# Schedule, tables and the first node product of a graph network in one block

**Trace summary.** How to read it: one execution, slowest core, us unless ns; L and a number is a source line. 1 busy time by engine, 2 the same in 40 slices (tenths; PEclk the granted TensorE clock), 3 DMA queues, 4 the chain that set the end, 5 groups by cost and what they waited for, 6 DMA issues and landing times. The chain is left out here.

```text
span 6136.3 us, 137016 instructions
## 1 busy us (share of the span) xinstructions
PE 4566.6 (74%) x27964; PEld 3686.4 (60%) x27964; DVE 4155.8 (68%) x15471; ACT 2649.5 (43%) x7433; POOL 4201.2 (68%) x4750
## 2 busy tenths in 40 slices
PE   1788888868888888589999987999999844444443
PEld 0577777767777777467777765666666533333332
DVE  5377777765777777479999984877777644444444
ACT  0266666634666666412222225888888610000003
POOL 1377777745777777377777764777777667777774
PEclk9799999988999999799999998999999965555556
DMA  4487787866777787489999872555555535555552
GB/s 124 127 193 184 183 184 184 183 149 158 185 183 183 184 184 183 136 205 222 215 211 210 209 189 78 159 154 153 154 151 153 153 94 105 106 106 105 106 106 68
DMA packets 1321267, 969.32 MB, mean 158 GB/s; under 512 B 176533, under 2 KB 1250263, under 8 KB 1320901
## 3 DMA queue, kind: packets, MB, share of 16 engines
q1 hardware_dynamic: 747253, 443.66, 27.9%
q0 software_dynamic: 139056, 288.54, 21.8%
q10 hardware_dynamic: 434800, 235.47, 15.6%
HBM read 601.69 MB, written 374.60 MB: 159 GB/s over the span
## 5 line engine op out<-in xcount | busy, mean ns | idle before, releaser
L507 POOL DMA_INDIRECT as_rows<-xl,src x1664 | 1587.7, 954 | 648.4 <-issue 505.1
L507 POOL DMA_INDIRECT es_rows<-sv,src x832 | 817.1, 982 | 253.5 <-issue 251.7
L507 POOL DMA_INDIRECT ms_rows<-ha,src x832 | 796.8, 958 | 273.6 <-issue 251.6
L507 POOL DMA_INDIRECT ns_rows<-xd,src x832 | 790.3, 950 | 263.3 <-issue 253.2
L913 PE MATMUL as_banks<-ident,as_rows 128*128 128x128 f32 x3328 | 677.2, 285 | 315.5 <-DMA as_rows<-xl,src 304.6
L2213 PE MATMUL ns_total<-ns_rows,ns_pick 128*128 128x129 f32 x1664 | 429.9, 439 | 637.8 <-DMA ns_rows<-xd,src 606.8
L2213 PEld LDWEIGHTS ns_total<-ns_rows,ns_pick 128*128 128x128 f32 x1664 | 372.7, 329 | 695.0 <-DVE ns_pick L2225 459.0
L913 PEld LDWEIGHTS as_banks<-ident,as_rows 128*128 128x128 f32 x3328 | 507.5, 192 | 381.5 <-issue 374.5
L914 PE MATMUL as_banks<-as_hot_t,as_xr 128*128 128x128 f32 x3328 | 648.1, 277 | 0.0
L2225 DVE TENSOR_SCALAR ns_pick<-iota_f,dstrel 128x128 f32<-128x128 f32 x832 | 261.7, 315 | 564.3 <-PE ns_total L2213 564.3
L974 DVE SCALAR_TENSOR_TENSOR as_leaky<-as_banks,as_leaky 128x512 f32<-128x512 f32 x416 | 287.5, 691 | 474.2 <-ACT as_leaky L852 442.8
(11 more groups left out here) (362 smaller groups left out, 10758.5 us busy)
## 6 DMA issues: line engine op xcount, KB each, us to landing
slab_att<-as_acc ACTq DMA_DIRECT2D x416, 260.0 KB
as_xr<-xr SPq DMA_DIRECT2D x1664, 64.0 KB
slab_equi<-es_acc SPq DMA_DIRECT2D x208, 512.0 KB
slab_max<-ms_acc ACTq DMA_DIRECT2D x208, 258.0 KB
slab_norm<-ns_acc SPq DMA_DIRECT2D x208, 258.0 KB
as_dst_row<-dst_rows SPq DMA_DIRECT2D x416, 128.0 KB
ms_hb<-hb SPq DMA_DIRECT2D x832, 64.0 KB
as_rows<-xl,src POOLq DMA_INDIRECT x1664
```

The lines of the kernel that those rows point to most:

```text
L507: pool.indirect_dma_start(out=rows[:, q, j, 0:width], out_offset=None, in_=table, in_offset=bass.IndirectOffsetOnAxis(ap=t.src[:, n:n + 1] ...
```

**Starting point.**

| | us |
|---|---|
| median of 3 runs | 6136.23 (6131.18 to 6136.6) |
| profiled execution: its time | 6138.07 |
| profiled execution: span of the trace | 6136.3 |
| PE busy | 4566.6 (74%) |
| DVE busy | 4155.8 (68%) |
| ACT busy | 2649.5 (43%) |
| POOL busy | 4201.2 (68%) |

**Reference program.**

```python
# edges sorted by dst; every layer: x = layernorm(x + layer(x))
def gatv2_layer(x, Wl, bl, Wr, br, att, Wres, bias, src, dst):      # layer 0, twice
    xl = x @ Wl.T + bl
    xr = x @ Wr.T + br
    m = leaky_relu(xl[src] + xr[dst], 0.2)
    e = m @ att
    ex = exp(e - segment_max(e, dst)[dst])
    alpha = ex / segment_sum(ex, dst)[dst]
    return segment_sum(alpha[:, None] * xl[src], dst) + x @ Wres.T + bias
# layer 1: segment_max(relu([h[src], h[dst], edge_weight] @ W1 + b1) @ W2 + b2, dst)
# layer 2: h = silu(edge_attr_8 @ mW0 + mb0); h = silu(h @ mW1 + mb1); w = h @ mW2 + mb2
#          messages from w, x[src] and edge_attr_4, summed over dst
# layer 3: messages with degree norms, summed over dst
```

**Modification.** The three stages ahead of the first sweep become one block. The 48 counts over all 125 x 800 destinations become two steps: a comparison with the last element of each of the 125 chunks says which chunks lie wholly below a boundary, a product with a one-hot matrix picks the one chunk that the boundary cuts, and one count of that row per half finishes it. The window row is made by a product and no longer goes through DRAM. The nodes' loads, turns and products run on PE and ACT beside the schedule. The gathers of edge weights and of four and eight attributes move to the stage between the attention sweeps. The eight attributes are now stored in DRAM as rows by tile, and the third sweep (`equi_sweep`) loads them already turned; its own copy, transpose and copy are dropped. In the stage between the attention sweeps the slab buffer holds 4 batches, the skip bank one, and a ring of 4 holds the results. `max_nodes` reads the nodes from the input itself.

```diff
+def prepare(nc, t, x, src, dst, edge_weight, edge_attr_4, edge_attr_8, layers):
 ...
             @block.gpsimd
 ...
+                pool.wait_ge(s_lists, 16 * 6)
+                pool.wait_ge(s_offsets, 1)
+                for b in range(BLOCKS):
+                    gather(pool, src_i[:, b, :], t.src_all, "edge", b).then_inc(s_src[b], 16)
+                    gather(pool, dst_i[:, b, :], t.dst_all, "before", b).then_inc(s_dstb[b], 16)
 ...
             @block.vector
 ...
-                for w in range(1, WINDOWS):
-                    step(dve.tensor_scalar(below_junk[:, :], dst_f[:, :], float(w), 0.0, ALU.is_lt, ALU.add,
-                                           accum_out=below[0:COUNT_P, w - 1:w]))
-                dve.engine_nop().then_inc(s_counted, 1)
+                dve.tensor_copy(edge_of[:, 0:1], dst_c[:, CHUNK - 1:CHUNK])
+                step(dve.tensor_copy(edge_of[:, 1:2], prev_i[:, :]))
+                dve.tensor_scalar(dst_w[:, :], dst_c[:, :], 7, None, ALU.logical_shift_right)
+                dve.tensor_scalar(whole[:, :], limit[0:COUNT_P, :], edge_of[:, 0:1], None, ALU.is_gt)
+                step(dve.tensor_scalar(reached[:, :], limit[0:COUNT_P, :], edge_of[:, 1:2], None, ALU.is_gt))
+                dve.tensor_tensor(chosen[:, :], reached[:, :], whole[:, :], ALU.subtract)
+                step(dve.tensor_scalar(whole[:, :], whole[:, :], float(CHUNK), None, ALU.mult))
+                dve.tensor_copy(dst_b[:, :], dst_w[:, :]).then_inc(s_chosen, 1)
+                dve.wait_ge(s_picked, 1)
+                for h in range(2):
+                    last_below = dve.tensor_scalar(below_junk[:, h, :], bank[0:CUTS, h, 0:HALF], cut[0:CUTS, :], 0.0, ALU.is_lt, ALU.add,
+                                                   accum_out=below[:, h:h + 1])
 ...
             @block.tensor
+                pe.wait_ge(s_w, 16 * 18)
+                pe.wait_ge(s_dve, 2)
+                for i in range(2):
+                    for k in range(3):
+                        last_turn = pe.transpose(weights[:, i, k * P:(k + 1) * P], W[:, i, k, :], t.ident[:, :])
+                last_turn.then_inc(s_wturn, 1)
+                turn(0)
+                pe.wait_ge(s_chosen, 1)
+                for h in range(2):
+                    last_pick = pe.matmul(bank[0:CUTS, h, 0:HALF], chosen[:, :], dst_b[:, h * HALF:(h + 1) * HALF], start=True, stop=True)
 ...
+                pe.matmul(weights[:, 0, 0:CUTS], t.ones[0:COUNT_P, :], whole[:, :], start=True, stop=False)
+                pe.matmul(weights[:, 0, 0:CUTS], t.ones[0:CUTS, :], spread_below[:, :], start=False, stop=True).then_inc(s_total, 1)
 ...
+                for b in range(3, 6):
+                    products(b)
+                    turn(b + 1)
+                for b in range(3):
+                    tables(b)
+                products(6)
+                for b in range(3, BLOCKS):
+                    tables(b)
 ...
-def attention_nodes(nc, t, layer, x):
+def attention_nodes(nc, t):
 ...
             @block.gpsimd
+                def slabs(b):
+                    wait(pool, s_h, b - 3)
+                    load_last(nc, pool, mybir.EngineType.Pool, t, b, slice(4, BATCH), t.slab_att[0], acc[:, b % 4], s_slab_rest[b % 4])
+
+                def attributes(b):
+                    gather(pool, ew[:, b, :], t.ew_all, "ew", b).then_inc(s_ew[b], 16)
+                    gather(pool, ea4_block(b).rearrange("p e k -> p (e k)"), t.ea4_all, "ea4", b).then_inc(s_ea4[b], 16)
+                    wait(pool, s_ea8_rows, b - 1)
+                    gather(pool, ea8[:, b % 2, :], t.ea8_all, "ea8", b).then_inc(s_ea8[b % 2], 16)
+                run_batches([(0, slabs), (3, attributes)])
 ...
+                run_batches([(0, slabs), (5, ea8_store)])
+                sp.wait_ge(s_split, 1)
+                for i in range(3):
+                    for k in range(3):
+                        sp.dma_start(t.ew_rows[:, 3 * i + k, :].rearrange("(b p) e -> p b e", p=P), ew_parts[:, i]).then_inc(s_ew_out, 16)
 ...
             @block.vector
+                def attributes(b):
+                    dve.wait_ge(s_ea8[b % 2], 16 * (b // 2 + 1))
+                    wait(dve, s_ea8_out[b % 2], 16 * (b // 2))
+                    dve.tensor_copy(ea8_rows[:, b % 2], ea8[:, b % 2, :].rearrange("p (e k) -> p k e", k=8)).then_inc(s_ea8_rows, 1)
 ...
             @block.tensor
                 def skips(b):
-                    wait(pe, s_h, b - 1)
+                    wait(pe, s_h, b)
 ...
+                skips(0)
                 for b in range(NBATCH):
-                    if layer == 1 and b + 1 < NBATCH:
+                    turn(b)
+                    if b + 1 < NBATCH:
                         skips(b + 1)
-                    turn(b)
                     products(b)
 ...
 def equi_sweep(nc, t, mW0, mb0, mW1, mb1, mW2, mb2):
 ...
+                def radial_g(g, q, r):
+                    wait(sp, s_h0, g - 3)
+                    sp.dma_start(radial_t[:, q % 4, :], t.ea8_rows.rearrange("(g j) k e -> g (j k) e", j=GROUP)[bass.ds(g, 1)]
+                                 .rearrange("g r e -> (g r) e")).then_inc(s_radial_t[q % 4], 16)
 ...
-                run_groups(act, groups, [(0, radial_g), (2, hid0_g), (1, radial_t_g), (3, hid1_g), (3, scaled_g), (4, pick_g)])
+                run_groups(act, groups, [(2, hid0_g), (3, hid1_g), (3, scaled_g), (4, pick_g)])
```

More of the change, by code:

```diff
@@ new lines, in prepare @@
+        rel_b = sb("rel_b", [P, BLOCKS, P], BF16)
+        seg_b = sb("seg_b", [P, BLOCKS, P], BF16)
+        seg = sb("seg", [P, BLOCKS, P])
+        last = sb("last", [P, BLOCKS, P])
+        W = sb("W", [P, 2, 3, P])
+        H = sb("H", [P, NBATCH, BATCH, D])
+        xl = sb("xl", [P, 4, BATCH, D])
+        weights = ctx.enter_context(nc.psum_tensor("pp_weights", [P, 2, 512], F32))
+        turned = ctx.enter_context(nc.psum_tensor("pp_turned", [P, 2, 512], F32))
+        prod = ctx.enter_context(nc.psum_tensor("pp_prod", [P, 2, 512], F32))
@@ L233, in prepare_schedule @@
+        bank = ctx.enter_context(nc.psum_tensor("pp_bank", [P, 2, 512], F32))
         s_iota = sem("s_iota")
         s_fill = sem("s_fill")
+        s_dst = sem("s_dst")
+        s_prev = sem("s_prev")
+        s_lists = sem("s_lists")
         s_copy = sem("s_copy")
-        s_dst = sem("s_dst")
+        s_x = [sem(f"s_x{b}") for b in range(NBATCH)]
+        s_w = sem("s_w")
         s_dve = sem("s_dve")
-        s_counted = sem("s_counted")
-        s_total = sem("s_total")
-        s_windows = sem("s_windows")
@@ new lines, in prepare @@
+        s_wturn = sem("s_wturn")
+        s_wt = sem("s_wt")
+        s_bias = sem("s_bias")
+        s_chosen = sem("s_chosen")
+        s_picked = sem("s_picked")
+        s_below = sem("s_below")
+        s_total = sem("s_total")
+        s_offsets = sem("s_offsets")
+        s_src = [sem(f"s_src{b}") for b in range(BLOCKS)]
+        s_dstb = [sem(f"s_dstb{b}") for b in range(BLOCKS)]
+        s_window_on = sem("s_window_on")
+        s_window_row = sem("s_window_row")
+        s_wrow = sem("s_wrow")
@@ L409, in gather @@
+        s_table = sem("s_table")
+        s_rows = sem("s_rows")
+        s_table_turn = sem("s_table_turn")
+        s_table_taken = sem("s_table_taken")
+        s_src_taken = sem("s_src_taken")
+        s_turn = sem("s_turn")
+        s_ht = sem("s_ht")
+        s_prod = sem("s_prod")
+        s_xl = sem("s_xl")
+        s_out = [sem(f"s_out{p}") for p in range(4)]
+        s_saved = sem("s_saved")
         def gather(pool, out, source, name, b):
@@ new lines, in _ @@
+                load_rows(sp, x, 0, H[:, 0], s_x[0])
+                sp.dma_start(t.src_all[EDGE0:EDGE0 + EDGES].rearrange("(p j) -> p j", p=P // 4),
+                             src.rearrange("(p j) -> p j", p=P // 4)).then_inc(s_lists, 16)
+                sp.dma_start(t.dst_all[EDGE0:EDGE0 + EDGES].rearrange("(p j) -> p j", p=P // 4),
+                             dst.rearrange("(p j) -> p j", p=P // 4)).then_inc(s_lists, 16)
+                for b in range(1, NBATCH - 1):
+                    load_rows(sp, x, b, H[:, b], s_x[b])
@@ L448, in _ @@
+                for a, k in ((t.ew_all, 1), (t.ea4_all, 4), (t.ea8_all, 8)):
+                    sp.dma_start(a[k * EDGES:].rearrange("(p j) -> p j", p=P), zeros[:, 0:k * TAIL // P]).then_inc(s_copy, 16)
+                sp.dma_start(t.slab_equi[TILES], zeros[:, 0:2 * D]).then_inc(s_copy, 16)
+                sp.wait_ge(s_copy, 16 * 7)
             @block.vector
@@ new lines, in _ @@
+                dve.wait_ge(s_total, 1)
+                dve.memset(first[:, 0:1], 0.0)
+                dve.memset(first[:, WINDOWS:], float(EDGES))
+                step(dve.tensor_scalar(first[:, 1:WINDOWS], weights[:, 0, 0:CUTS], float(EDGES), None, ALU.min))
+                step(dve.tensor_tensor(count[:, :], first[:, 1:], first[:, 0:WINDOWS], ALU.subtract))
+                step(dve.tensor_scalar(rounded[:, :], count[:, :], float(P - 1), None, ALU.add))
```

(202 more changed lines are left out.)

468 lines of the change are left out of this document (177 added, 291 removed).

**Forecast.** It took the kernel, where the change acts, as a chain of blocks with nothing beside them. An earlier first sweep (-128 us) and a longer stage between the attention sweeps (+32) gave -96 us: 6040 us, 8 times in 10 between 6008 and 6070.

**Effect.** Change in run time: -1.6%.

The changed kernel takes 6035.76 us (median of 4 runs, 6028.41 to 6048.74) against 6136.41 us before, a ratio of 0.9844 with a 95% interval from 0.9832 to 0.9856 (the two medians alone give 0.9836). The profiled execution took 6028.41 us, with a span of 6026.5 us, 109.8 us under the 6136.3 us before; it is the fastest of the four, and the medians lie 100.7 us apart.

The account below looks back on a forecast made before the run.

Parts of the forecast that it names:

- The new start, about 95 us: First block: the first sweep starts near 95 us, about 128 us earlier than its 224.5 us.
- run beside this: First block: the node products run beside the chain of weights, boundary, schedule, gathers and tables, with no time of their own.
- weights landed: First block: PE's first instruction waits for the weights, whose loads share queues with the copies, until about 40 us.
- boundary chain and schedule, to the first index gather: First block, after the weights: the boundary chain and the schedule take some 12 us more.
- fourteen gathers: First block, after the schedule: fourteen gathers at about 1.29 us each, some 18 us.
- tables' landing and turning, end of the block: First block, after the gathers: the tables' landing, turning and the end of the block take some 20 to 25 us.
- the predicted chain: First block: weights, boundary chain and schedule, fourteen gathers and tables follow one another and set the first sweep's start.
- The counts, 47.3 us that nothing overlaps: Before the first sweep: 48 counts on DVE take 47.3 us unoverlapped; after the change they shrink to a few short operations.
- The attributes, 59.8 us of waiting and turning: Before the first sweep: attribute tables cost PE 38.4 us waiting for gathers beside 21.4 us turning; the node stage needs neither.
- The stage between the sweeps, 32 us longer: Between the attention sweeps: 21 added gathers, split, nine stores, one skip bank and contention lengthen the 65 us by about 32.
- The third sweep unchanged: Third sweep: bound by POOL's gathers, 1070 us with gaps; what ACT and PE lose lies off the path, no gain.
- the way to the slower side: Added gathers starve the stage between sweeps, third sweep's loads come late: 0.7 us for 208 groups, about 6186 us; slower 0.03.

**Why the time was predicted right, and which step was wrong.**

**What made the kernel faster.** The first sweep's gathers start at 97.2 us and not at 224.5 us, 127.4 us earlier, and the stage between the attention sweeps gives 28.7 us back; the difference, 98.7 us, is the measured gain (6136.4 to 6035.8 us, by medians) within a few us. The main cause is the first of the two: a chain of blocks became one block, in which search, gathers, tables and node batches run beside each other, and the attributes left it for a stage where they cost 22.0 us.

Three edits show what the 127.4 us come from, though none of them measures a share of it. With the gathers and turns of the four and eight attributes left out of the kernel before, its first gather came 45.1 us earlier, and the run's own zero fills held DVE up for 8.7 us on top. With the node turns and products of the changed kernel put behind its tables in place of beside them, its first gather came 44.5 us later in the slowest of its executions; by medians, each set beside the kernel before as measured with it, it lost 46.0 us. With the 48 counts put back in place of the two-step search the first gather came 23.0 us later. The three make 112.6 us, but they were taken from two different kernels and do not add up. The 44.5 us cannot all be gain: in the kernel before, the whole node stage, from its first load at 185.75 us to the gather at 224.54, took 38.8 us, and its batches came 3.66 us apart, against 9.2 us in that run. Rows of the kernel before:

```profile
185.75 8.96 SPq L608 DMA_DIRECT2D an_H<-x_pad  x7
...
205.88 1.83 PE L716 MATMUL an_prod<-att_wt,hT 128*128 128x128 f32 x14 [1.07 <-ACT hT L669]
207.54 0.93 PE L709 MATMUL an_turned<-ident,an_H 128*128 128x128 f32 x7
209.54 1.83 PE L716 MATMUL an_prod<-att_wt,hT 128*128 128x128 f32 x14 [1.07 <-ACT hT L669]
```

Two more things went, which no run isolated. The window row no longer goes to DRAM and back between two blocks; before, its store was issued at 67.0 us and the first table gather started at 80.1 us. And seven gathers of edge weights no longer stand among the fourteen of the index lists, where a gather started every 1.25 us, so about 9 us (an estimate from that spacing).

**The new start, about 95 us.** Measured: 97.2 us. The number was right, the way to it was not. The prediction put a row of steps one behind the other and said that the node products "run beside this". Its steps, and what they took:

| step | predicted | measured |
|---|---|---|
| weights landed | 40 us | 23.5 us |
| boundary chain and schedule, to the first index gather | 12 us | 21.1 us |
| fourteen gathers | 18 us | 17.6 us |
| tables' landing and turning, end of the block | 20 to 25 us | 35.0 us |

The step that failed is the work on PE that was taken as free. PE works through its program in the order written, and a batch of nodes costs it 6 to 10 us. The first batch and the turns of the second stand ahead of the boundary product, from 24.9 to 37.6 us; with all batches moved behind the tables that product stood at 27.8 us in place of 38.1. At the other end the tables, ready on DVE by 65.3 us, were turned between 80 and 94.5 us behind further batches, and the last batch's result was stored only from 92.05 us on. With the bias products alone left out the first gather came 14.8 us earlier, where the predicted chain allows 3.3 us. So two errors cancelled, and that the start was met within 2.2 us is luck: weights that landed 16.5 us earlier than put down, and a chain of batches on PE and ACT that was taken as free. (The 128 us by which the prediction let the start move up are also 1.5 us short of its own 224.5 less 95.)

The batches became dearer than they were. The bias products are one of the change's own additions; before, DVE added the bias while it copied the products, and PE waited 1.07 us for ACT in a batch. Now ACT makes both copies of a batch, and PE waited 2.03 us for it in three of the seven.

The 40 us for the weights leaned on a wait of 34.4 us that was read as their loading. The rows of the kernel before show less:

```profile
57.11 0.66 PE L289 MATMUL ps_total<-ps_below,ones 125*128 125x48 f32 x2 [57.11 <-DVEq L308]
...
79.34 0.36 SPq L431 DMA_DIRECT2D pt_W<-in_L_gnn_l_Wl_dram  x1
...
92.12 1.54 PE L489 MATMUL pt_weights<-ident,pt_W 128*128 128x128 f32 x6 [34.35 <-DMA att_cols<-in_L_gnn_l_att_dram]
```

PE had been idle since 57.8 us, but the first of these loads was issued only at 79.34 us, in the next block, and all had landed 12.8 us later. In the changed kernel, beside the copies, they took 22.7 us, from 0.84 to 23.52 us.

The Trainium skill, DMA: Bandwidth & Descriptors, section Queues, rings and completion order, says that each DMA engine goes round between the queue rows that have work, a packet at a time. The trace is in keeping with it, though no run put it to the test: the weights, on ACT's queue, had landed 6.6 us after their last issue began at 16.93 us, although SP's queue was issuing bulk loads of the nodes from 4.78 us on, for 15.2 us.

**The counts, 47.3 us that nothing overlaps.** No other engine computed beside them, but the bulk copies ran there (DMA busy share 0.93 from 0 to 40 us). They were on the path, but taking them away is worth 23.0 us in the new block, since the boundary product waits for the weights too: even with the node products moved out of its way it stood only at 27.8 us. The prediction did not add the 47.3 us as a gain, it rebuilt the block from its new start, and that is why this did not hurt it.

**The attributes, 59.8 us of waiting and turning.** Taking the 84 turns and their 14 gathers out of the kernel before brought 45.1 us, or about 54 (an estimate) with DVE's 8.7 us. The rest of the 59.8 us stayed, since in that run the stores of the tables, issued until 137.3 us, stood behind the last turn at 133.3 us; before, they were hidden behind the attributes.

**The stage between the sweeps, 32 us longer.** Measured: 28.7 us. Without any attribute work the stage lasted 71.4 us, against 93.4 us in the changed kernel and 64.7 us before: 22.0 us for the attributes and 6.7 us for ring, bank and order. With the edge weights alone taken out of it, it lasted 82.2 us, so 11.2 us of the 22.0 go with them: the split and the nine stores at the stage's end, as up to DVE's last copy of attribute rows the stage was no shorter (75.9 us against 75.1). The mechanism was as the prediction told it, the size 3 us too high.

**The third sweep unchanged.** Its gathers ran from first to last start in 1068.5 us, before in 1069.4. ACT lost two copies and PE one turn in each of 208 groups there, and POOL kept its 253.5 us of gaps between gathers. The loads of rows already turned did not come late: PE waited 12.5 us for them once, at the start of the sweep, and not again, so the way to the slower side did not come about.

**The clock.** The prediction had taken no price for it. The Trainium skill, TensorE: Matmul & The Clock Gate, Part 1, has the gate at one of two levels, 1.2 or 2.4 GHz. The rows of the changed kernel's first block agree: the same 14 products took 1.83 us from 60.3 us on, where the granted clock was 1.00, and 3.36 us from 75.7 us on, where it was 0.50 (busy time by stretch; the clock is the third number from the end):

```profile
33.00:36.30 3.30, 3.30 (x16) 3.30 (x16) 0.00 (x0) 0.00 (x0) 0.00 (x0) 1.00 0.75 242
60.30:62.10 1.80, 1.80 (x17) 1.79 (x17) 1.73 (x10) 0.00 (x0) 1.50 (x2) 1.00 0.70 196
75.70:79.00 3.30, 3.30 (x16) 3.30 (x16) 0.00 (x0) 0.00 (x0) 0.00 (x0) 0.50 0.00 0
```

From 33.0 us on they took 3.36 us too although the row shows 1.00, so the clock shown for the first part of the block does not go with the durations there and is not to be relied on. From 64 to 97 us the mean was 0.64, and 0.60 with all batches in one row behind the tables. The kernel before ran six of its seven batches at 1.83 us for the 14 products. An estimate from these rows: products of 21.7 us and bias products of 19.6 us would be 12.8 and 12.2 us at the short durations (1.83 and 1.74 us a batch), so the low level costs some 16 us of PE's time in this block. No run isolated it, and what holds the clock down here stays open.

**What to carry to other kernels.**

When stages are merged, write down the order of the engine that serves both and add up what it does; "beside" is only free for work on engines that have nothing else on the path, and a product that replaces an add on an engine with room can cost more than it saves: here the bias products brought the sweep's start 14.8 us later. Work taken off the head of a kernel and put between two later stages costs there also what comes behind everything else of the stage: here 11 of 22 us was a tail, which in the first block cost nothing. A wait says what ended it, not what filled it: look for when that load was issued before its length is used as a price. A search that looks like 47 us brings only what is left once the next wait, here the weights, takes its place.

**What the runs showed that was not expected.**

- A DVE operation on 128x7 elements, which took 0.17 us in the kernel before, took 8.70 us while POOL filled two tables with zeros (3.11 and 6.10 us); it ended when POOL did. The Trainium skill, SBUF — State Buffer, section Who interferes with whom, calls the port pair of the two engines an exclusive lock that is held for a whole instruction. The trace agrees that DVE stood still, and it stood across the border between two memsets as well: a long memset on POOL is not free because POOL is idle.
- The issue of a DMA held ACT for 7.04 us, against 0.37 us for most others. Compute behind it on the same engine waited, and PE behind that for 7.27 us. The DMA engines were busy (share 0.91 from 49 to 57 us), but hardly more than in the changed kernel (0.87), where the like store took 0.37 us at 48.96 us; why this one took longer stays open.
- The third sweep's first-to-last gather time varied between profiled executions though its gaps stayed at 253.5 or 253.6 us: 1068.5 us in the changed kernel, 1055.2 us in the run without the bias. The mean gather was 981 ns in one and 965 ns in the other. What lengthens it stays open.
